# Two queues for the last b stores, a scaled sum left in PSUM, and products over two banks

### What is the reference?

```python
x = x + _L0_conv_ref(_ln_c(x), ...)          # triangle product of two gated projections
t = _to_tokens(x)
t = t + _L0_ffn_ref(_ln_t(t), ...)           # recurrence along 1024 steps
x = _from_tokens(t, x)
x = x + _L1_conv_ref(_ln_c(x), ...)          # a second triangle product
t = _to_tokens(x)
t = t + _L1_ffn_ref(_ln_t(t), ...)           # 8 experts, the best 2 of each token

# the triangle product
a = m * sigmoid(zn @ w_ag + b_ag) * (zn @ w_ap + b_ap)
b = m * sigmoid(zn @ w_bg + b_bg) * (zn @ w_bp + b_bp)
p = einsum('bikc,bjkc->bijc', a, b)
out = (_layer_norm(p, ln_out_w, ln_out_b) @ w_z + b_z) * sigmoid(zn @ w_g + b_g)

# the recurrence: Wx is x @ W.T, normalised over all tokens, scaled and shifted
yt = sigmoid(wx_t + yt @ V.T)

# the experts
top_p, top_i = top_k(softmax(x @ router_w + router_b), 2)
out[n] = sum over the two of top_p / sum(top_p) * (x[n] @ expert_w[e] + expert_b[e])
```

### What does the change do?

Three places change. In a conv layer the last block's stores of the second half go out on ScalarE's queue after its last sigmoid, in four transfers, while SyncE's queue keeps the four of the first half. In the recurrence VectorE writes the sum back over the product in its PSUM bank, and ScalarE reads it there. In the experts' layer the four banks become one tile of four, and one VectorE instruction multiplies two neighbouring banks (1,024 elements of a partition instead of 512); the order of the four blocks, and the semaphores that count them, follow from that.

```diff
@@ -269,7 +269,7 @@
             sp.wait_ge(masked, u.div(PER) * PER)
             chunks = bass.ds(u.mod(PER) * PIECE, PIECE)
             blk = u.div(PER, -PER)
-            for k in range(H):
+            for k in range(H if blk < NB - 1 else 1):
                 sp.dma_start(b_dram[blk // RB, chunks, :, k, blk % RB].rearrange("n p i c -> p n (i c)"),
                              b_stage[:, blk % 2, k, chunks].rearrange("p n i c -> p n (i c)")
                              ).then_inc(b_stored[blk % 2], 16)
@@ -523,6 +523,11 @@
             normalise(s + 3, 1)
 
         run(act, step)
+        act.wait_ge(masked, G)
+        for piece in range(PIECES):
+            chunks, blk = bass.ds(piece * PIECE, PIECE), NB - 1
+            act.dma_start(b_dram[blk // RB, chunks, :, 1, blk % RB].rearrange("n p i c -> p n (i c)"),
+                          b_stage[:, blk % 2, 1, chunks].rearrange("p n i c -> p n (i c)")).then_inc(b_stored[blk % 2], 16)
 
     @block.tensor
     def _(pe):
@@ -1203,7 +1208,6 @@
     W = SH * N
     start, found, gap = (room[:, k * W:(k + 1) * W].rearrange("p (s i) -> p s i", s=SH) for k in range(3))
     ring = room[:, 3 * W:5 * W].rearrange("p (q s i) -> p q s i", q=2, s=SH)
-    pre = room[:, 5 * W:5 * W + LANES * HALF].rearrange("p (q i) -> p q i", q=LANES)
     worst, ones_col = m.sb("worst", [P, 1]), m.sb("ones_col", [P, 1])
     again = m.sb("again", [P, 1], I32)
     pl = [banks[q // 2][:, q % 2, 0:HALF] for q in range(LANES)]
@@ -1276,7 +1280,7 @@
             for q in range(LANES):
                 sh, cols = lane(q)
                 dve.wait_ge(product, n * LANES + q + 1)
-                dve.scalar_tensor_tensor(pre[:, q, :], wx[:, sh * STEPS + k, cols], scale[:], pl[q], ALU.mult, ALU.add
+                dve.scalar_tensor_tensor(pl[q], wx[:, sh * STEPS + k, cols], scale[:], pl[q], ALU.mult, ALU.add
                                          ).then_inc(summed, 1)
 
         def hand_on(to, ends):
@@ -1321,7 +1325,7 @@
             for q in range(LANES):
                 sh, cols = lane(q)
                 act.wait_ge(summed, n * LANES + q + 1)
-                act.activation(here[:, sh, cols], pre[:, q, :], ACT.Sigmoid, bias=shift[:]).then_inc(y_made, 1)
+                act.activation(here[:, sh, cols], pl[q], ACT.Sigmoid, bias=shift[:]).then_inc(y_made, 1)
 
         def first_step(n, k, here, last):
             if k % SAVE == 0:
@@ -1403,7 +1407,8 @@
         rt = m.ps("routing")
         po = m.ps("po")
         tb = m.ps("tb")
-        pb = [m.ps(f"spread{q}") for q in range(4)]
+        spread = m.ps("spread", (P, 4, 512))
+        pb = [spread[:, q, :] for q in range(4)]
 
         loaded, folded, weights_made = (m.sem(n) for n in ("loaded", "folded", "weights_made"))
         x_in = [m.sem(f"x_in{q}") for q in range(8)]
@@ -1414,7 +1419,7 @@
             m.sem(n) for n in ("counted", "var_made", "scaled", "multiplied", "known", "xn_made", "xt_made", "zt_made", "l_made", "l_copied"))
         ranked, weighed, share_made, w_made, w_turned, w_copied, w_split = (
             m.sem(n) for n in ("ranked", "weighed", "share_made", "w_made", "w_turned", "w_copied", "w_split"))
-        spread_made = [m.sem(f"spread_made{q}") for q in range(4)]
+        spread_made = [m.sem(f"spread_made{q}") for q in range(2)]
         xe_made = m.sem("xe_made")
         xn_dve = m.sem("xn_dve")
         SHARED = 8
@@ -1422,8 +1427,8 @@
         e_made, y_copied, y_turned, turned_copied, out_made, seen = (
             m.sem(n) for n in ("e_made", "y_copied", "y_turned", "turned_copied", "out_made", "seen"))
         RANK_STEPS, WEIGH_STEPS = 8, 6
-        BLOCKS = R * H
-        FOURS = [[(0, 0), (1, 1), (0, 2), (1, 3)], [(1, 0), (0, 1), (1, 2), (0, 3)]]
+        PAIRS = R * H // 2
+        FOURS = [[(0, 0), (0, 2), (1, 1), (1, 3)], [(1, 0), (1, 2), (0, 1), (0, 3)]]
         FIRST, LAST, HEAD, TAIL = -13, G + 2, 16, 16
 
         def run(eng, step):
@@ -1467,7 +1472,7 @@
                     sp.wait_ge(zt_made, u.n + 1)
                     if (u - 8).real:
                         sp.sem_inc(seen, 1)
-                        sp.wait_ge(xe_made, (u.n - 7) * BLOCKS)
+                        sp.wait_ge(xe_made, (u.n - 7) * PAIRS)
                         sp.sem_inc(seen, 1)
                     for h in range(H):
                         for e in range(2):
@@ -1545,16 +1550,16 @@
                 def scale_inputs(u, g, k):
                     if not u.real:
                         return
-                    h, i = FOURS[g][k]
+                    h, i = FOURS[g][2 * k]
                     if g == 0 and k == 0:
                         dve.wait_ge(doubled[u.mod(8)], u.div(8) * (16 * H * 2) + 16 * H * 2)
                         if (u - 2).real:
                             dve.wait_ge(e_made, (u.n - 1) * H)
                     dve.wait_ge(spread_made[k], u.n * 2 + g + 1)
-                    dve.tensor_tensor(xe[u.mod(2)][:, :, h, i * P:(i + 1) * P],
-                                      pb[k][:].rearrange("p (e t) -> p e t", e=EP),
-                                      xd[u.mod(8)][:, h, i * P:(i + 1) * P].unsqueeze(1).to_broadcast([P, EP, P]),
-                                      ALU.mult).then_inc(xe_made, 1)
+                    dve.tensor_tensor(xe[u.mod(2)][:, :, h, :].rearrange("p e (i t) -> p e i t", t=P)[:, :, i::2, :],
+                                      spread[:, 2 * k:2 * k + 2, :].rearrange("p i (e t) -> p e i t", e=EP),
+                                      xd[u.mod(8)][:, h, :].rearrange("p (i t) -> p i t", t=P)[:, i::2, :].unsqueeze(1)
+                                      .to_broadcast([P, EP, 2, P]), ALU.mult).then_inc(xe_made, 1)
 
                 def take_weights():
                     dve.wait_ge(folded, 1)
@@ -1577,7 +1582,7 @@
                 def step(s):
                     turn = s.mod(4)
                     four = s + 4 - turn
-                    for k in range(4):
+                    for k in range(2):
                         scale_inputs(s, 0, k)
                     measure(s + 11, 0)
                     if turn == 0:
@@ -1827,21 +1832,21 @@
                         pe.wait_ge(w_split, u.div(4) + 1)
                         pe.sem_inc(seen, 1)
                     if g or (u - 1).real:
-                        pe.wait_ge(xe_made, (2 * u.n + g) * R)
+                        pe.wait_ge(xe_made, u.n * PAIRS + g * 2)
                         pe.sem_inc(seen, 1)
                     rows = wt16[(u.base // 4) % 2][:, u.mod(4) * P:(u.mod(4) + 1) * P]
                     for e in range(EP):
                         for k, (h, i) in enumerate(FOURS[g]):
                             ins = pe.matmul(pb[k][:, e * P:(e + 1) * P], select[32 * i:32 * i + 32, h, e, :],
                                             rows[32 * i:32 * i + 32, :], start=True, stop=True)
-                            if e == EP - 1:
-                                ins.then_inc(spread_made[k], 1)
+                            if e == EP - 1 and k % 2:
+                                ins.then_inc(spread_made[k // 2], 1)
 
                 def add_experts(u, half):
                     if not u.real:
                         return
                     if half == 0:
-                        pe.wait_ge(xe_made, (u.n + 1) * BLOCKS)
+                        pe.wait_ge(xe_made, (u.n + 1) * PAIRS)
                         pe.sem_inc(seen, 1)
                         if (u - 1).real:
                             pe.wait_ge(y_copied, u.n)
```

### What does the profiler show before the change?

How to read it: one execution, slowest core, us unless ns; L and a number is a source line. 1 busy time by engine, 2 the same in 40 slices (tenths; PEclk the granted TensorE clock), 3 DMA queues, 4 the chain that set the end, 5 groups by cost and what they waited for, 6 DMA issues and landing times. The chain is left out here.

```text
span 1850.2 us, 38459 instructions
## 1 busy us (share of the span) xinstructions
PE 1605.2 (87%) x10716; PEld 1054.3 (57%) x10716; DVE 1426.6 (77%) x4779; ACT 1212.6 (66%) x2950; POOL 1010.1 (55%) x1722
## 2 busy tenths in 40 slices
PE   5999989986859879879999989997849999999987
PEld 3444459775745468645555568885744444444442
DVE  6999950555969979889999821567959999999986
ACT  5999956332749879748888855334846766666641
POOL 5888840344767700057777710456865666666642
PEclk9999999999989989979999999998958999999999
DMA  4687764678885364047888774888965666666642
GB/s 129 192 225 201 216 194 138 213 263 270 313 313 162 115 245 174 2 139 233 236 249 245 212 210 127 258 284 280 379 195 158 188 182 189 179 185 186 176 134 84
DMA packets 387912, 373.41 MB, mean 202 GB/s; under 512 B 155040, under 2 KB 303264, under 8 KB 385696
## 3 DMA queue, kind: packets, MB, share of 16 engines
q1 hardware_dynamic: 342688, 304.32, 55.2%
q10 hardware_dynamic: 45056, 67.13, 10.6%
HBM read 186.80 MB, written 150.99 MB: 183 GB/s over the span
## 5 line engine op out<-in xcount | busy, mean ns | idle before, releaser
L563 PE MATMUL cp_pv<-conv_weight,cp_zt 64*128 64x320 f32 x2048 | 363.8, 463 | 33.7 <-DVE cp_b_stage L355 24.0
L1554 DVE TENSOR_TENSOR ex_xe<-ex_spread,ex_xd 128x512 f32<-128x512 f32 x512 | 317.3, 681 | 20.4 <-PE ex_spread L1835 17.4
L353 DVE SCALAR_TENSOR_TENSOR a_res<-cp_pv,cp_mask,cp_sig 128x64 f32<-128x64 f32 x1024 | 263.5, 322 | 50.9 <-ACT cp_sig L512 42.3
L512 ACT ACTIVATE cp_sig<-cp_pv 128x384 f32<-128x384 f32 x512 | 243.1, 490 | 68.6 <-PE cp_pv L563 64.5
L563 PEld LDWEIGHTS cp_pv<-conv_weight,cp_zt 64*128 64x128 f32 x2048 | 175.2, 186 | 165.7 <-issue 142.1
L1851 PE MATMUL ex_po<-ex_xe,ex_expert 128*64 128x512 f32 x1024 | 249.5, 608 | 0.0
L773 PE MATMUL cp_pv<-a_res,cc_room 128*128 128x256 f32 x896 | 209.6, 384 | 14.0 <-DMA cc_room<-b_scratch 10.8
L492 ACT ACTIVATE cp_xn<-cp_x,cp_lift,cp_rstd 128x64 f32<-128x64 f32 x512 | 195.7, 438 | 36.8 <-POOL cp_lift L440 36.8
L773 PEld LDWEIGHTS cp_pv<-a_res,cc_room 128*128 128x128 f32 x896 | 171.3, 197 | 37.8 <-DMA cc_room<-b_scratch 18.7
L885 POOL TENSOR_TENSOR cc_p<-cc_p,cc_room 128x512 f32<-128x512 f32 x64 | 103.7, 1620 | 147.3 <-DVE cc_room L854 143.6
L1699 ACT ACTIVATE ex_xn<-ex_x,ex_lift,ex_rstd 128x64 f32<-128x64 f32 x480 | 171.5, 429 | 17.7 <-POOL ex_lift L1619 17.7
(11 more groups left out here) (207 smaller groups left out, 3317.9 us busy)
## 6 DMA issues: line engine op xcount, KB each, us to landing
gate_scratch<-cp_sig SPq DMA_DIRECT2D x128, 256.0 KB, 2.8
b_scratch<-cp_b_stage SPq DMA_DIRECT2D x128, 256.0 KB, 3.9
cc_room<-b_scratch SPq DMA_DIRECT2D x128, 256.0 KB, 3.0
ex_xd<-ex_xt SPq DMA_DIRECT2D x256, 128.0 KB, 2.6
cp_x<-in_x SPq DMA_DIRECT2D x64, 256.0 KB, 3.4
cc_room<-gate_scratch ACTq DMA_DIRECT2D x64, 256.0 KB, 4.3
cc_p<-in_x SPq DMA_DIRECT2D x64, 256.0 KB, 4.7
after_conv<-cc_p ACTq DMA_DIRECT2D x64, 256.0 KB, 3.7
```

Source lines behind the costliest of these rows:

```text
L353: dve.scalar_tensor_tensor(a_res[:, h, :, row], bank[:, h, 3 * C:4 * C], mask_sb[:, h, row:row + 1], sig[u.mod(2)][:, 0, h, i, :], ALU.mul ...
L512: act.activation(sig[u.mod(2)][:, :, :, i, :].rearrange("p k h c -> p h k c"), pv[slot(u, i)][:, :, 0:3 * C].rearrange("p h (k c) -> p h k ...
L563: pe.matmul(pv[slot(u, i)][:, h, 0:COLS], zt[u.mod(2)][half, i * P:(i + 1) * P], weight[half, :], start=True, stop=True).then_inc(v_made, 1)
L1554: dve.tensor_tensor(xe[u.mod(2)][:, :, h, i * P:(i + 1) * P], pb[k][:].rearrange("p (e t) -> p e t", e=EP), xd[u.mod(8)][:, h, i * P:(i + ...
```

### How fast was the old version?

| | value |
|---|---|
| time, median of 3 runs | 1846.29 us (1845.77 to 1848.07) |
| profiled execution | 1851.94 us, its span 1850.2 us |
| busy: TensorE, VectorE, ScalarE, GpSimd | 1605.2, 1426.6, 1212.6, 1010.1 us |
| middle of the experts' layer, 1500 to 1700 us | TensorE busy 189.85 us, VectorE 194.02 us of 200 |
| whole experts' layer, 1360 to 1850 us | TensorE busy 442.50 us, VectorE 441.65 us of 490 |
| most of the recurrence, 690 to 770 us | TensorE busy 79.64 us, VectorE 72.22 us, ScalarE 76.09 us of 80 |
| first chunk sums of the first conv layer | TensorE idle 3.28 us for a chunk, ScalarE idle 14.11 us for a b store |

### Did it help?

The edit hardly moved the run time (-0.34%).

Over 20 runs of each kernel the change takes 1842.76 us (median) where the kernel before takes 1848.71 us: a ratio of 0.9966, 95% interval 0.9954 to 0.9977, so 4 to 9 us faster. The forecast was 17 us. Single runs of either kernel spread over about 12 us (1835.43 to 1847.68 us, and 1842.74 to 1854.24 us), so a single profile tells less of the total than of its stages: the two profiled executions differ by 14 us, of which the recurrence and the experts' layer hold 4.8 us and the rest of the kernel 9 us, most of it in code that the change doesn't touch (the second half of the first conv layer took 207.1 us in the profile before, 200.2 us after, and anything from 197 to 206 us in the profiles of the experiments).

What follows compares the result with a forecast made beforehand. The prediction took the experts' layer as the largest part, with VectorE and TensorE both nearly full. It subtracted 13 us there, 4 us for stores and nothing for the recurrence: 1846 - 17 = 1829 us, range 1818 to 1840.

Steps and rivals of the forecast that it cites:

- The cost of a product over two banks: Experts' layer: a 1,024-element product takes about 1.2 us, two in a row 2.32 us instead of 2.47.
- The share of it that lies on the path: Experts' layer: two thirds of VectorE's 19 us saving, 13 us, shortens the kernel; elsewhere TensorE is the limit.
- The stores on two queues: Conv layers: chunk loads go out some 4 us sooner, last store hardly sooner; 2 us a layer, 4 in all.
- The recurrence: Recurrence's sum and sigmoid through PSUM: no row prices either, so nothing counted, 4 us either way over 80 steps.

### Why was the prediction wrong?

The direction was right, the size was not: 17 us were forecast, and 6 us (0.34%, interval 0.23 to 0.46%) were measured. The main cause is that TensorE, not VectorE, paces most of the experts' layer, so that the products over two banks, shorter by 0.12 us in each of 128 groups (15 us of VectorE's work), brought only 2.7 us. The layer repeats itself every four units, and TensorE's spreads cut such a cycle into eight half units. Four of them lasted 3.20 or 3.37 us before and after to 0.01 us, with TensorE's work back to back in them. When half of VectorE's products were left out of the changed kernel altogether, 137 us of its work, the layer became only 22.9 us shorter, and TensorE was then busy 197.82 of 200 us. And when half of TensorE's experts' products were left out instead, the products over two banks shortened a cycle by 0.9 us at the same granted clock, 14 us over the layer, and not by 0.15.

- **The cost of a product over two banks: right.** It was sized at 1.2 us from a product of 512 elements and one operation on 256, and measured 1.215 us; two in a row were to take 2.32 us instead of 2.47 and took 2.35. The Trainium skill, in "Vector Engine (DVE) Microarchitecture Reference", section 5.2, gives about 75 ns for an instruction in a stream of integers besides its columns. This trace comes near it: the 0.12 us that two instructions fewer saved here come to 60 ns each.
- **The share of it that lies on the path: wrong, and this is the step that failed.** The forecast put VectorE's saving at 19 us, saw TensorE wait for these products at 55 of 128 places, 30.2 us in all, and went on: "I count two thirds, 13 us." Under a fifth came out: 2.7 of the 15 us that VectorE saved. Already the count of places gives 43% and not two thirds; 45 of the 55 stand in three half units of the eight, and at such a place the saving still has to survive to the next wait. Of the four half units a cycle that are not simply TensorE's, one fell by 0.24 us and one by 0.13 us; one grew by 0.11 us, because VectorE, arriving earlier, now waits for a GpSimd result that comes 4.39 us after the spread in both kernels (its waits for this result rose from 2.4 to 5.7 us); and one grew by 0.12 us, in which TensorE's routing transposes start 0.06 to 0.07 us after GpSimd has made the shares in both kernels, and GpSimd made them 0.13 us later after the spread. The sum is 0.14 us a cycle, 2.2 us over 16. VectorE's waits for the spread rose from 17.4 to 28.7 us, which is where most of the saving went.
- **The stores on two queues: 4 us forecast, no gain shown.** With them alone the kernel ran at 0.9991 (0.9972 to 1.0009) of the time before. The forecast saw the DMA engines 92% busy and still gave 2 us a layer for loads that go out some 4 us sooner. They went out 1.7 us sooner (7.0 us after the last masking and not 8.8, means of eight and ten layers): in the second layer the four stores left to SyncE kept its queue until 7.2 us after the masking, and all eight had kept it until 8.6. And they landed no sooner (13.1 and 13.3 us), on engines that were 0.89 busy: TensorE stood 3.72 us for the chunk instead of 3.67, and the last store freed ScalarE after 14.56 us instead of 14.48. The Trainium skill says so in "DMA: Bandwidth & Descriptors", section "Issuing engines are not separate DMA queues": transfers started on several engines at once run on the same 16 DMA engines, and only issue time is saved. This trace agrees: 1.7 us of issue time, and nothing at the landing.
- **The recurrence: nothing forecast, 2.1 us gained.** Writing the sum to PSUM made it 8 ns longer (347 to 355 ns), and reading it there made the sigmoid 21 ns shorter (388 to 367 ns). The step is a closed loop of product, sum and sigmoid over four lanes, in which each engine's waits are for the one before it. In the sweep VectorE's sums of a step came every 1.363 us before and every 1.338 us after (medians), and 0.025 us over 80 steps is 2.0 us, what the stage lost but for 0.1. The two durations make 13 ns of it in a lane's chain; where the other 12 ns come from no run shows. The forecast left this at zero for want of a row; it lay within the 4 us allowed for it.
- **The range.** 1818 to 1840 us missed 1842.76, mostly by the 13 us of the experts' layer, of which 2.7 came. The base moved too: 1846.29 us was the median of three runs, 1848.71 us that of twenty.

### What carries over to other kernels?

When two engines are both over 90% busy, cut the stage at the hand-over between them and read each piece for the engine whose rows stand without gaps; only the pieces paced by the engine you speed up can become shorter, and each of them only until the next wait, which may be a third engine's. The other engine's recorded waits (here 30.2 us in all) are a ceiling, not an estimate: leaving out half of VectorE's products took 23.0 us of those that were left, and the layer became 22.9 us shorter. And a second queue did nothing here for a burst of transfers while the DMA engines were 88 to 92% busy, so look at their share in that very stretch first.

### What did the runs show of the hardware?

- TensorE's granted clock followed its load. In the experts' layer TensorE was busy 93 to 94% of the time in the kernels with whole work and was granted 0.98 to 0.99 of full speed. With half of the experts' products left out of its work it was busy 80 to 81% and was granted 0.85 to 0.88, in turns of the two levels (1.2 and 2.4 GHz); one run of products took 1.98 us at the lower level where it took 1.08 at the higher. In the kernel before, taking this work from TensorE left the time as it was (ratio 1.0027).
- A scaled sum of 128 columns that already reads PSUM costs 8 ns more when it writes PSUM instead of SBUF (355 against 347 ns), and a sigmoid of 128 columns costs 21 ns less when it reads PSUM (367 against 388 ns). Over all profiles the medians are 347 to 348 against 352 to 355 ns, and 388 to 390 against 363 to 367 ns.
- Eight stores of 256 KB, issued while loads were under way and the DMA engines were 0.88 to 0.89 busy, had all landed 12.4 us after the last masking from one queue (mean of ten layers) and 12.5 us from two (mean of eight).
